# Bias rows, a table load, identity transposes and quantizer steps in the last third of a Mamba + FP4 feed-forward kernel

### What does this kernel compute?

```python
def block(x):                       # (4, 512, 128) fp32
    x = x + layernorm(attn(layernorm(x)))
    return x + layernorm(ffn(layernorm(x)))

def attn(x):                        # Mamba, d_inner 256, 16 states
    h = layernorm(x) * g + b
    h = h + (h @ sq_w + sq_b)
    y = mamba(h)                    # in_proj, conv, scan over time, gate silu(z), out_proj
    y = y * (y @ srw_w + srw_b)
    return h_in + res_scale * y

def fp4(v):                         # blocks of 16 along the last axis
    scale = max(max(abs(v)) / 6, 1e-12)
    return nearest_e2m1(v / scale) * scale

def ffn(x):                         # I = 352
    h = silu(fp4(x) @ fp4(w_gate).T) * (fp4(x) @ fp4(w_up).T)
    return fp4(h) @ fp4(w_down).T
```

### What does the change do?

The two bias matmuls of the `sb` banks are issued one each in steps 15 and 16 of the state loop, in place of both ahead of the last gathering (step 18); `sb` 0 moves to bank 4 and gate 0 to bank 2. The load of the SiLU table moves from step 13 of ScalarE's loop to behind the loop. The first `FILL` count goes from 22 to 30, the `WARM` counts from 36 to 58 and from 18 to 32. The three VectorE steps of the input quantizer cover both halves in one instruction each. The two turned halves share a bank and are copied out by one ScalarE instruction, and gate and up run in the order g0, u0, g1, u1. In the last norm the loops over j are joined, so that all steps of half 0 are issued ahead of those of half 1.

```diff
-FILL = (22, 4, 6, 14, 4, 4)
+FILL = (30, 4, 6, 14, 4, 4)
-WARM = {("hfqT", 0): 36, ("hqT", 0): 18}
+WARM = {"hfqT": 58, "hqT": 32}
...
 # ScalarE
-                if s == 13:
-                    nc.scalar.preload_act_table_set("silu_and_others")
...
+            nc.scalar.preload_act_table_set("silu_and_others")
             for j in range(C):
                 act.wait_ge(S["ot_ready"], j + 1)
...
-            nc.scalar.activation(hfT[:, 0], bank[BANK["hfqT", 0]][:, 0:P], ACT.Copy).then_inc(S["hfT_ready"], 1)
+            nc.scalar.activation(flat(hfT), bank[BANK["hfqT"]][:, 0:C * DM], ACT.Copy).then_inc(S["hfT_ready"], 1)
...
 # TensorE
-                if s == NS + 2:
-                    for j in range(C):
-                        if j == 0:
-                            pe.wait_ge(S["row_in"], 16)
-                            pe.wait_ge(S["wT_read"], 2)
-                        nc.tensor.matmul(bank[BANK["sb", j]][:, 0:2 * DM], ones[:, 0:P], srb[:, :], start=True, stop=False)
                 if s >= 3:
                     state = s - 3
                     pe.wait_ge(*scaled(state))
...
+                if s in (NS - 1, NS):
+                    j = s - NS + 1
+                    pe.wait_ge(S["row_in"], 16)
+                    pe.wait_ge(S["wT_read"], 1)
+                    nc.tensor.matmul(bank[BANK["sb", j]][:, 0:2 * DM], ones[:, 0:P], srb[:, :], start=True, stop=False)
...
-            def turned_input(j):
-                pe.wait_ge(S["hfq_ready"], j + 1)
-                transposed(bank[BANK["hfqT", j]][:, 0:P], ht[:, j]).then_inc(S["hfqT_ready"], 1)
+            def turned_input():
+                pe.wait_ge(S["hfq_ready"], 1)
+                for j in range(C):
+                    last = transposed(bank[BANK["hfqT"]][:, tile(j)], ht[:, j])
+                last.then_inc(S["hfqT_ready"], 1)
...
-            warm(Y, WARM["hfqT", 0])
+            warm(Y, WARM["hfqT"])
             pe.wait_ge(S["wT_read"], 4)
-            turned_input(0)
-            gate(0)
-            turned_input(1)
-            up(0)
-            gate(1)
-            up(1)
-            warm(Y, WARM["hqT", 0])
+            turned_input()
+            pe.wait_ge(S["hfT_ready"], 1)
+            for j in range(C):
+                gate(j)
+                up(j)
+            warm(Y, WARM["hqT"])
...
 # VectorE
-            for j in range(C):
-                dve.wait_ge(S["hfM_ready"], j + 1)
-                nc.vector.scalar_tensor_tensor(ht[:, j], hlift[:, j], FLOOR, hx[:, j], ALU.max, ALU.add).then_inc(S["lift_ready"], 1)
...
-            nc.vector.tensor_copy(hfT[:, 1], bank[BANK["hfqT", 1]][:, 0:P]).then_inc(S["hfT_ready"], 1)
+            dve.wait_ge(S["hfM_ready"], C)
+            nc.vector.scalar_tensor_tensor(flat(ht), flat(hlift), FLOOR, flat(hx), ALU.max, ALU.add).then_inc(S["lift_ready"], 1)
+            dve.wait_ge(S["lift_ready"], 1)
+            nc.vector.scalar_tensor_tensor(flat(ht), flat(hlift), FLOOR, flat(ht), ALU.max, ALU.subtract,
+                                           reverse1=True).then_inc(S["low_ready"], 1)
+            dve.wait_ge(S["low_ready"], 1)
+            dve.wait_ge(S["sc_ready"], C)
+            both = flat(sc).unsqueeze(2).broadcast_to([P, C * LB, BLK])
+            nc.vector.tensor_tensor(blocks(flat(ht)), blocks(flat(ht)), both, ALU.mult).then_inc(S["hfq_ready"], 1)
...
                 nc.vector.tensor_scalar(ve345[:, j, 2, 0:1], mv345[:, j, 2, 1:2], EPS, None, ALU.add).then_inc(S["mv5"], 1)
-            for j in range(C):
                 nc.vector.tensor_scalar(dmc[:, j], bank[BANK["down", j]][:, 0:DM], mv345[:, j, 2, 0:1], None,
                                         ALU.subtract).then_inc(S["dm_ready"], 1)
-            for j in range(C):
                 dve.wait_ge(S["rs5"], j + 1)
```

More of the change, by code:

```diff
@@ L680, in _ @@
                 last.then_inc(S["ot_ready"], 1)
-            def turned_input(j):
-                pe.wait_ge(S["hfq_ready"], j + 1)
-                transposed(bank[BANK["hfqT", j]][:, 0:P], ht[:, j]).then_inc(S["hfqT_ready"], 1)
+            def turned_input():
[3 more added lines that the diff above has]
+                last.then_inc(S["hfqT_ready"], 1)
             def gate(j):
-                pe.wait_ge(S["hfT_ready"], j + 1)
                 nc.tensor.matmul(bank[BANK["g", j]][:, 0:F], hfT[:, j], wguT[:, 0, :], start=True,
```

### Where does the old version spend its time?

How to read it: one execution, slowest core, us unless ns; L and a number is a source line. 1 busy time by engine, 2 the same in 40 slices (tenths; PEclk the granted TensorE clock), 3 DMA queues, 4 the chain that set the end, 5 groups by cost and what they waited for, 6 DMA issues and landing times. The chain is left out here.

```text
span 98.2 us, 1582 instructions; the slowest of 8 cores (94.3 to 98.2 us)
## 1 busy us (share of the span) xinstructions
PE 70.7 (72%) x531; PEld 55.8 (57%) x531; DVE 69.2 (71%) x164; ACT 49.4 (50%) x108; POOL 53.5 (55%) x69
## 2 busy tenths in 40 slices
PE   3937999999944666849945999849798049915830
PEld 3926886566732543637834888747697026804720
DVE  1364369595799899778789996952388862999351
ACT  0904075949893199998965675792010111321100
POOL 5158980003687999999999999400025850110040
PEclk9996699999999999999996559999999975998555
DMA  1985000003475480000000000000000000000001
GB/s 46 128 234 164 0 0 0 0 13 114 118 192 111 151 170 8 3 0 3 0 0 0 7 0 0 0 0 0 7 0 0 0 0 0 3 0 0 0 0 53
DMA packets 3804, 3.75 MB, mean 38 GB/s; under 512 B 506, under 2 KB 2772, under 8 KB 3796
## 3 DMA queue, kind: packets, MB, share of 16 engines
q1 hardware_dynamic: 3236, 3.17, 12.4%
q10 hardware_dynamic: 560, 0.48, 2.6%
HBM read 3.50 MB, written 0.15 MB: 37 GB/s over the span
## 5 line engine op out<-in xcount | busy, mean ns | idle before, releaser
L839 DVE TENSOR_TENSOR_SCAN hs<-bank,h0T,dB 128x256 f32<-128x256 f32 x32 | 21.9, 732 | 2.8 <-issue 1.3
L308 POOL TENSOR_TENSOR dB<-du,Bbc 128x512 f32<-128x512 f32 x16 | 20.2, 1276 | 0.6 <-DVE du L813 0.6
L411 ACT ACTIVATE bank<-delta,negA 128x256 f32<-128x256 f32 x32 | 14.0, 479 | 8.2 <-DVE hs L839 8.1
L486 PE MATMUL bank<-ident,hs 128*128 128x128 f32 x64 | 11.1, 299 | 8.4 <-DVE hs L839 5.8
L486 PE MATMUL bank<-ident 128*128 128x128 f32 x108 | 15.3, 299 | 1.7 <-POOL ones L254 1.7
L486 PEld LDWEIGHTS bank<-ident 128*128 128x128 f32 x108 | 14.0, 157 | 3.2 <-POOL ones L254 1.7
L486 PEld LDWEIGHTS bank<-ident,hs 128*128 128x128 f32 x64 | 7.5, 150 | 11.4 <-DVE hs L839 9.6
L210 POOL TENSOR_TENSOR E<-E,duT 128x512 f32<-128x512 f32 x10 | 12.7, 1271 | 1.4 <-ACT E L403 1.4
L486 PE MATMUL bank<-ident,hc 128*128 128x128 f32 x64 | 10.4, 293 | 0.0
L403 ACT ACTIVATE E<-bank 128x512 f32<-128x512 f32 x16 | 8.9, 601 | 1.8 <-PE bank L570 1.0
L570 PE MATMUL bank<-diagA,rest 64*128 64x256 f32 x64 | 8.5, 396 | 0.0
(11 more groups left out here) (147 smaller groups left out, 125.7 us busy)
## 6 DMA issues: line engine op xcount, KB each, us to landing
Bbc<-b_rows SPq DMA_DIRECT2D x7, 256.0 KB, 3.6
head<-in_head ACTq DMA_DIRECT2D x1, 320.0 KB, 6.0
Bbc<-b_rows SPq DMA_DIRECT2D x2, 128.0 KB, 3.2
wraw<-in_w_down SPq DMA_DIRECT2D x1, 176.0 KB, 5.0
xs<-in_x SPq DMA_DIRECT2D x1, 128.0 KB, 3.0
xs<-in_x ACTq DMA_DIRECT2D x1, 128.0 KB, 4.4
wraw<-in_w_gate SPq DMA_DIRECT2D x1, 128.0 KB, 4.7
wraw<-in_w_up SPq DMA_DIRECT2D x1, 128.0 KB, 4.6
```

Source lines behind the costliest of these rows:

```text
L308: nc.gpsimd.tensor_tensor(dB[:, state % HR], du1[:, :, :], row, ALU.mult).then_inc(S["dB_ready"], 1)
L411: nc.scalar.activation(bank[DECAY[state % 2]][:, dt * W:(dt + 1) * W], delta1[:, dt], ACT.Exp, scale=negA[:, dt, state:state + 1]).then_in ...
L486: return nc.tensor.matmul(out, src, ident[0:m, 0:m], start=start, stop=stop, is_transpose=True)
L839: nc.vector.tensor_tensor_scan(hs[:, state % HSR, dt], bank[DECAY[state % 2]][:, dt * W:(dt + 1) * W], dB[:, state % HR, dt], h0T[:, q, dt ...
```

### How long did it take before?

| quantity | before |
|---|---|
| time, median of 2 runs | 100.02 us (99.35 to 100.69) |
| time of the profiled execution | 99.95 us |
| its span, slowest core (core 1) | 98.2 us |
| spans of the 8 cores | 94.3 to 98.2 us |
| PE busy | 70.7 us, 72% |
| DVE busy | 69.2 us, 71% |
| ACT busy | 49.4 us, 50% |
| POOL busy | 53.5 us, 55% |
| mean granted TensorE clock, core 1 | 0.888 |
| mean granted TensorE clock, other cores | 0.915 to 0.942 |

### What was expected?

Nothing was taken as throughput-bound; only the chain of handovers between TensorE, VectorE and ScalarE counts. Gains of 1.1 (bias rows, load), 0.7 (gate, net of joining), 0.8 (tail) and 0.2 (filling) sum to 2.8 us, giving 97.2 us, range 95.8 to 98.9.

### What happened to the run time?

The edit saved 2.2% of the run time.

| quantity | before | after |
|---|---|---|
| median | 99.51 us (10 runs, 98.75 to 100.69) | 97.15 us (11 runs, 96.90 to 97.78) |
| time of the profiled execution | 99.95 us | 97.15 us |
| slowest span / spans of the 8 cores | 98.2 / 94.3 to 98.2 us | 95.4 / 93.7 to 95.4 us |
| median span of the 8 cores | 95.3 us | 94.5 us |
| mean granted clock of the cores | 0.888 to 0.942 | 0.925 to 0.980 |

The ratio is 0.9778, 95% interval 0.9736 to 0.9819. Ratios leave out runs over 1.5% above a kernel's fastest, which for the kernel before is a good part of them, so the median of all runs stands beside each. The kernel is 2.4 us faster, and the interval doesn't settle whether that is over 2%. The spans tell more: the median core gained 0.8 us, the slowest one 2.8. The time is the slowest core's span and 1.75 us in both executions (99.95 - 98.2, 97.15 - 95.4), so it follows the slowest core alone.

What follows compares the result with a forecast made beforehand.

Steps and rivals of the forecast that it cites:

- the term of the filling: Start of the kernel: the longer filling may close core 1's early clock dip, 0.2 us on the average.
- Bias rows and table load: End of the state loop: bias matmuls (1.13 us) move where TensorE waits, table load leaves ScalarE's path; about 1.1 us off.
- Clock at the gate: Gate stage: longer transpose runs shorten the pauses before which the clock falls; gate 0 and up 0 give back 1.4 us.
- Joining the quantizer: Input quantizer: half 0 waits for half 1, turning and copying come after; costs some 0.7 us, leaving net 0.7 gained.
- Tail: Down projection of half 0 (1.65 us) takes about half at full clock, second turning queues behind it; 0.8 us gained.
- The strongest way to a slower kernel: Added transposes run at half speed, TensorE not free for quantized rows: some 3 us, about 102 us; slower by over 2%: 0.05.

### Why the prediction held, and which of its steps did not

The forecast was 97.2 us, measured were 97.15. It had taken 2.8 us off a median of 100.02 of two runs. Over ten runs the median before is 99.51, and the gain 2.4 us. The sum held, but its terms did not: the term of the filling was about seven times too small, and those of the bias rows, of the clock at the gate and of the tail were too large, taken over all cores. That they cancelled is luck.

**The main cause is the first filling, and it was forecast at 0.2 us "on the average".** With the filling lengthened from 22 to 30 transposes and nothing else changed, the kernel took 97.80 us against 99.22. The whole change without that lengthening took 98.90, so by the medians it is worth 1.4 to 1.75 of the 2.4 us. Before, TensorE stood idle for 1.28 and 1.50 us on two cores between the filling and the first real work, and their clock fell to half in the stretch from 7 to 12 us. These two started their first scan at 20.3 and 20.4 us, the median of all eight lay at 18.6. On the slowest core after it came at 19.1. With 14 transposes in the changed kernel the way from the first normalization to the first scan was 1.2 to 2.4 us longer than its usual 12.33 on all eight. The prediction saw this dip on the core that the page shows, and then put it at an average over the cores. That was the wrong measure: the time is the slowest core's, and one late core costs the full amount.

**Bias rows and table load: forecast 1.1 us, measured 0.5 from the last scaling on.** The forecast let all of the 1.13 us of bias matmuls leave the path. The mechanism was right, the size was not. The second bias matmul still stands ahead of the last two gatherings in TensorE's order and ends after the last scaling, so the path got shorter by 0.47 us (1.87 to 1.40). The table load stood on the path on one core of eight before, the one shown on the page of before: its last scaling waited 1.58 us for TensorE, those of the others 0.80 to 0.82. And the first bias matmul has come onto the path on the slowest core after. TensorE was late there after a stretch at half clock, turned the last scanned state only behind this matmul, and the last scaling waited 1.34 us in place of 0.75. With both moves undone the kernel took 97.86 us, 0.7 more. The Trainium skill, "ScalarE: Activation LUTs", section "What ACT_TABLE_LOAD costs", puts the load alone at about 1283 ns, and the traces agree: 1.28 us, wherever it stood.

**Clock at the gate: forecast 1.4 us back, measured 0.7 on the average.** The forecast assumed that the full clock lasts through gate 0 and up 0 on the cores that count. The later, longer runs of transposes kept it for the first gate matmul on three cores of eight, and through up 0 on two. Those two took 13.36 us for this stage, one with both matmuls at half clock 14.62, so the price was about right and the share of cores was not. With the changed kernel's later runs shortened again none kept the clock, and the kernel took 98.20 us. The Trainium skill, "TensorE: Matmul & The Clock Gate", section "What's actually happening", calls the slow clock the default and says that activity lifts it. The traces agree: with a filling of 14 these first transposes took 0.23 us each, the 58 ahead of the quantized input 0.11.

**Joining the quantizer: forecast a loss of 0.7 us, and it is one.** Half 0 waits for half 1, as the forecast said. On cores with the full clock it costs 0.74 us (13.36 against 12.62), on the average 0.98 (14.00 against 13.02). Part of the average is the clock: with separate halves four cores kept it through all gate and up matmuls, with joined ones two. With this part undone the kernel took 96.08 us. So the gate stage gained nothing on the average (13.88 before, 14.00 after), where 0.7 had been forecast. The slowest core gained 0.62, since the slowest one after happened to be one of the two that kept the clock. The Trainium skill, "VectorE: DVE Perf Modes", in the section on the TRN2 errata, says that one large tile pays the fixed latency once where small ones pay it each. The traces agree, 0.42 us for both halves against 0.29 for one, but the saving went to half 1, which had slack.

**Tail: forecast 0.8 us, measured 0.3 on the average and 0.7 on the slowest core** (12.42 to 12.17, 12.74 to 12.04). With both later runs of transposes short the tail of the changed kernel took 12.70, so they give 0.5. Finishing half 0 before reading half 1 takes 0.27 back on cores that run the down projections fast: 11.77 us before, 12.04 after. The prediction named this order, without a price for it.

The strongest way to a slower kernel, transposes that themselves run slowly and overrun, did not come: the 58 took 6.50 us on every core and the 32 took 3.66 on seven and 4.05 on one, and the turnings began within 0.15 us of the quantized rows being ready on all eight.

The undone parts add up to the measured gain: 97.15 + 1.75 (filling) + 1.05 (later runs) + 0.7 (bias, load) - 1.07 (quantizer) = 99.6 us, measured before were 99.51. The medians come from different sessions, and that of the shortened later runs is rough (97.59 to 99.17), so the match is luck to a few tenths. That the final order of the halves costs in the time is argued from the traces; it wasn't run alone.

### What carries over to other kernels?

A kernel on several cores is as slow as its slowest one. Look at that core, and weigh a disturbance that hits one core in four by its full size. The slowest core of one execution is also a draw of bad luck, so compare the same stretch over all cores and both ways. Filler work at a start whose data come at scattered times (the first normalization started at 5.2 to 6.5 us on the cores before) has to reach nearly to the latest arrival (with 22 and 30 transposes pauses of up to 0.8 us cost nothing to speak of, and those over 1 us cost 1.1 to 1.6): it may delay a core whose rows come early, but that core has slack against the slowest.

Join two halves only where the second one is the late one. In a chain where the consumer is busy with half 0 when half 1 arrives, joining saves instructions and loses time.

A small matmul moved off one critical place into idle time of TensorE needs idle time on every core. On a core whose clock had dipped before that place the idle time was gone, and what followed came 0.6 us later (a wait of 1.34 us against 0.75). This is read from one core's trace and wasn't run alone.

### What was not expected of the hardware?

The clock records can't be read alone. With a filling of 14, core 1 shows a granted clock of 1.00 from 7 to 12 us, and its transposes ran at 0.23 us each and its first projection took 1.62 us (1.10 at full speed). The records show a fall, but not a clock that never rose. The duration of a matmul of known shape tells it.

The same 2.9 us from the last idle transpose to the first gate matmul, with 0.41 us of work in them, kept the full clock on one core (0.86 us for the matmul) and lost it on another (1.54). What else decides stays open.
